# Graph kernel: degrees finished in three parts, y0 split between ACT and DVE, h written out

### What is the reference?

```python
# 50000 nodes of 64 features, 50000 edges sorted by dst
h = relu(layernorm(x))
deg = segment_sum(edge_weight, dst)
dinv = where(deg > 0, rsqrt(deg), 0)
w = dinv[src] * edge_weight * dinv[dst]
z, acc = h, h / 4
for _ in range(3):
    z = segment_sum(z[src] * w[:, None], dst)
    acc = acc + z / 4
x = x + acc
h = relu(layernorm(x))
x = x + attention_and_gru(h, edge_index, edge_attr_16, weights)   # second layer
```

### What does the change do?

The statistics are shared 47 to 9 in each chunk (XA), and DVE takes chunks 3 to 6 of them after the lists. Degrees are finished in three parts (tiles 0 to 119, 120 to 247, 248 to 391), each with its own transposes, matmuls and inverse roots, between the batches of one-hots. ACT's loop over h is written out; ACT then writes y0 of groups 0 to 22, DVE that of groups 23 to 48. The integer tables are made after y0.

```diff
-XA = 14
+XA = 9
+YA = 23
+PARTS = ((0, 120, 0, 4), (120, 248, 4, 5), (248, NT, 5, 7))
...
             for g in range(NC):
                 k = g % 4
-                sp.wait_ge(y_made, g + 1)
+                if g < YA:
+                    sp.wait_ge(y_act, GC * (g + 1))
+                else:
+                    sp.wait_ge(y_made, g + 1 - YA)
                 sp.dma_start(grouped(t_y[0], g), by_group(Y[k])).then_inc(y_first[k], 16)
...
             act.wait_ge(x_shaped, 1)
-            with act.Fori(0, NC) as t:
+            for c in range(NT):
+                S.activation(bigt[:, c, 0:D], bigt[:, c, 0:D], ACT.Relu, bias=shift[:, c:c + 1], scale=rstd[:, c:c + 1]).then_inc(h_done, 1)
+            act.wait_ge(h_done, NT)
+            for g in range(YA):
+                k = g % 4
+                for n, (a, b, _, _) in enumerate(PARTS):
+                    if a == g * GC:
+                        act.wait_ge(deg_ready, n + 1)
+                if g >= 4:
+                    act.wait_ge(y_first[k], 16 * (g // 4))
                 for i in range(GC):
-                    c = GC * t + i
-                    hc = big[:, bass.ds(c * W2, D)]
-                    S.activation(hc, hc, ACT.Relu, bias=shift[:, bass.ds(c, 1)], scale=rstd[:, bass.ds(c, 1)]).then_inc(h_done, 1)
+                    c = g * GC + i
+                    S.activation(Y[k][:, i * D:(i + 1) * D], bigt[:, c, 0:D], ACT.Copy, scale=dinv[:, c:c + 1]).then_inc(y_act, 1)
...
             for q in range(NQ):
+                if q in (77, 97):
+                    turn_degrees(q // 97)
+                if q in (81, 101):
+                    by_node(q // 101)
                 pe.wait_ge(deg_hot, q + 1)
...
-            for c in range(XC - 2):
+            for c in range(3):
                 shape_x(c)
...
-            for c in range(XC - 2, XC):
+            for c in range(3, XC):
                 shape_x(c)
...
+            def factors_of(n):
+
+                dve.wait_ge(deg_done, n + 1)
+                a, b = PARTS[n][0:2]
+                deg = ps[0][:, a:b]
...
+                link(v.tensor_tensor(dinv[:, a:b], r, dl, ALU.mult))
+                dve.sem_inc(deg_ready, 1)
+
+            def first_rows(g):
+
+                m = g % 4
+                dve.wait_ge(h_done, GC * (g + 1))
+                dve.wait_ge(y_first[m], 16 * (g // 4))
+                v.tensor_tensor(Y[m][:, :].rearrange("p (i w) -> p i w", w=D),
+                                bigt[:, g * GC:(g + 1) * GC, 0:D],
+                                dinv[:, g * GC:(g + 1) * GC].unsqueeze(2).to_broadcast([P, GC, D]), ALU.mult).then_inc(y_made, 1)
+
+            degree_hots(0, 76)
+            sum_degrees(0)
+            degree_hots(76, 80)
+            copy_degrees(0)
+            degree_hots(80, 84)
+            factors_of(0)
+            degree_hots(84, 96)
+            sum_degrees(1)
+            degree_hots(96, 100)
+            copy_degrees(1)
+            degree_hots(100, 104)
+            factors_of(1)
+            degree_hots(104, NQ)
+            sum_degrees(2)
+            copy_degrees(2)
+            early_rows = PARTS[1][1] // GC
+            for g in range(YA, early_rows):
+                first_rows(g)
+            factors_of(2)
+            for g in range(early_rows, NC):
+                first_rows(g)
```

More of the change, by code:

```diff
@@ L175, in build @@
         sel = [scr[0:RT, c * STEPS:(c + 1) * STEPS] for c in range(4)]
-        seln = [space[0:NQ, 4 * B * P + 4 * GW + k * NT:4 * B * P + 4 * GW + (k + 1) * NT] for k in range(B - 1)]
-        seln.append(hotf[3][0:NQ, NT + P // 2:2 * NT + P // 2])
-        degT = hotf[0][0:NQ, :]
+        in_block = [min(P, STEPS - k * P) for k in range(B)]
+        seln = [scr[:, (k + 1) * NT:(k + 2) * NT] for k in range(B)]
+        degT = work[:, 1536:1536 + B * P]
         x_junk = edge_s[:, 0:XA * D]
@@ L218, in build @@
         psT, psH, psE, psC = ps[0:2], ps[2:5], ps[5], ps[6]
-        ntc = sb("ntc", [NQ, B])
+        ntc = sb("ntc", [P, B])
         et_row = lst[0:1, 512:512 + STEPS]
@@ L245, in build @@
         x_stat = sem("x_stat")
-        deg_hot, deg_used, deg_summed, deg_turned, deg_copied, deg_done = [sem("deg_" + n) for n in (
-            "hot", "used", "summed", "turned", "copied", "done")]
+        deg_hot, deg_used, deg_moved, deg_turned, deg_done, deg_ready = [sem("deg_" + n) for n in (
+            "hot", "used", "moved", "turned", "done", "ready")]
+        y_act = sem("y_act")
         x_shaped, h_done, y_made, y_first = sem("x_shaped"), sem("h_done"), sem("y_made"), [sem(f"y_first{k}") for k in range(4)]
@@ L852, in _ @@
             for k in range(B):
-                mm = T.matmul(ps[7][0:NQ, k:k + 1], nt_row[0:1, k * NQ:(k + 1) * NQ], ones[0:1, 0:1], start=True, stop=True)
+                mm = T.matmul(ps[7][0:in_block[k], k:k + 1], nt_row[0:1, k * P:k * P + in_block[k]], ones[0:1, 0:1], start=True, stop=True)
             mm.then_inc(lists_used, 1)
@@ L857, in _, with turn_degrees, by_node @@
             pe.sem_inc(deg_used, 4)
+            def turn_degrees(n):
+                _, _, first, end = PARTS[n]
+                pe.wait_ge(deg_moved, 2 * n + 1)
+                for k in range(first, end):
+                    mm = T.transpose(ps[1 + n][0:in_block[k], (k - first) * P:(k - first + 1) * P], degs[:, k * P:k * P + in_block[k]], ident[:, :])
+                mm.then_inc(deg_turned, 1)
+            def by_node(n):
+                a, b, _, end = PARTS[n]
+                pe.wait_ge(deg_moved, 2 * n + 2)
+                for k in range(end):
+                    mm = T.matmul(ps[0][:, a:b], degT[0:in_block[k], k * P:(k + 1) * P], seln[k][0:in_block[k], a:b], start=k == 0, stop=k == end - 1)
+                mm.then_inc(deg_done, 1)
             for q in range(NQ):
+                if q in (77, 97):
+                    turn_degrees(q // 97)
+                if q in (81, 101):
+                    by_node(q // 101)
                 pe.wait_ge(deg_hot, q + 1)
@@ L863, in _ @@
                 mm.then_inc(deg_used, 1)
[L864 to L872, removed]
+            turn_degrees(2)
+            by_node(2)
             pe.wait_ge(tops_ready, 1)
@@ L1145, in _ @@
             dve.wait_ge(lists_used, 3)
-            link(v.tensor_copy(ntc[:, :], ps[7][0:NQ, 0:B]))
+            link(v.tensor_copy(ntc[:, 0:B - 1], ps[7][:, 0:B - 1]))
+            link(v.tensor_copy(ntc[0:in_block[B - 1], B - 1:B], ps[7][0:in_block[B - 1], B - 1:B]))
             for k in range(B):
-                link(v.tensor_scalar(seln[k][:, :], iota_s[0:NQ, 0:NT], ntc[:, k:k + 1], None, ALU.is_equal))
+                n = in_block[k]
+                link(v.tensor_scalar(seln[k][0:n, :], iota_s[0:n, 0:NT], ntc[0:n, k:k + 1], None, ALU.is_equal))
             link(v.tensor_copy(iota_nb, iota_n[:, :]))
             dve.sem_inc(lists_ready, 1)
-            for c in range(XC - 2, XC):
+            for c in range(3, XC):
                 shape_x(c)
@@ L1176, in _ @@
             dve.sem_inc(x_shaped, 1)
[L1178 to L1184, removed]
@@ L1185, in _, with degree_hots @@
-            dve.wait_ge(deg_used, NQ + 4)
-            parts3 = psum[:, 0:4 * STEPS].rearrange("p (s w) -> p s w", w=4)
[L1187 to L1190, removed]
+            def degree_hots(first, end):
+                with dve.Fori(first // 4, end // 4) as t:
+                    for k in range(4):
+                        q = 4 * t + k
+                        dve.wait_ge(deg_used, 4 * t + k + 1)
+                        v.tensor_tensor(hotb[k].rearrange("p (i w) -> p i w", w=P), iota_nb.unsqueeze(1).to_broadcast([P, B, P]),
+                                        drel_b[:, bass.ds(q * B, B)].unsqueeze(2).to_broadcast([P, B, P]),
+                                        ALU.is_equal).then_inc(deg_hot, 1)
@@ new lines, in _, with sum_degrees @@
+            parts3 = psum[:, 0:4 * STEPS].rearrange("p (s w) -> p s w", w=4)
+            def sum_degrees(n):
+                _, _, first, end = PARTS[n]
+                a, b = first * P, min(end * P, STEPS)
+                dve.wait_ge(deg_used, 4 + (b + B - 1) // B)
+                link(v.tensor_copy(degs[:, a:b], parts3[:, a:b, 2]))
+                link(v.tensor_tensor(degs[:, a:b], degs[:, a:b], parts3[:, a:b, 1], ALU.add))
+                link(v.tensor_tensor(degs[:, a:b], degs[:, a:b], parts3[:, a:b, 0], ALU.add))
+                dve.sem_inc(deg_moved, 1)
@@ new lines, in copy_degrees @@
+            def copy_degrees(n):
+                _, _, first, end = PARTS[n]
+                dve.wait_ge(deg_turned, n + 1)
+                full = [k for k in range(first, end) if in_block[k] == P]
+                link(v.tensor_copy(degT[:, full[0] * P:(full[-1] + 1) * P], ps[1 + n][:, 0:len(full) * P]))
+                if len(full) < end - first:
+                    link(v.tensor_copy(degT[0:in_block[end - 1], (end - 1) * P:end * P], ps[1 + n][0:in_block[end - 1], len(full) * P:(len(full) + 1) * P]))
+                dve.sem_inc(deg_moved, 1)
```

(15 more changed lines are left out.)

### Where does the old version spend its time?

How to read it: one execution, slowest core, us unless ns; L and a number is a source line. 1 busy time by engine, 2 the same in 40 slices (tenths; PEclk the granted TensorE clock), 3 DMA queues, 4 the chain that set the end, 5 groups by cost and what they waited for, 6 DMA issues and landing times.

```text
span 3480.3 us, 54513 instructions
## 1 busy us (share of the span) xinstructions
PE 2326.3 (67%) x11346; PEld 2069.5 (59%) x11347; DVE 2131.5 (61%) x6979; ACT 1192.2 (34%) x4176; POOL 2347.2 (67%) x2372
## 2 busy tenths in 40 slices
PE   3224777776787876677774667886767666666664
PEld 1214777775777775666673556775655555555553
DVE  6997555554555545998784222111777777777776
ACT  7860111111111111111114663112555554555553
POOL 0006777776777766777773777776677777777775
PEclk7555555555555555555555555555887788778777
DMA  7029222221222223774448999886111111111110
GB/s 158 1 76 146 53 50 53 50 53 43 50 53 50 54 56 95 211 211 136 140 143 237 260 260 228 205 211 141 22 25 24 23 24 25 24 24 25 25 23 16
DMA packets 457319, 322.25 MB, mean 93 GB/s; under 512 B 320145, under 2 KB 354446, under 8 KB 457138
## 3 DMA queue, kind: packets, MB, share of 16 engines
q1 hardware_dynamic: 243122, 176.17, 19.0%
q0 software_dynamic: 75328, 76.20, 12.1%
q10 hardware_dynamic: 138688, 68.17, 6.8%
HBM read 191.73 MB, written 136.45 MB: 94 GB/s over the span
## 4 chain that ended last, share of the span: by engine, by line
POOL 38%; issue 21%; DMA 19%; PE 6%; DVE 3%; SPq 2%; ACT 1%; POOLq 1%; ACTq 0%; DVEq 0%
POOL space L519 29%; POOL out_dram L523 9%; DMA space<-t_y,srct_i 7%; DMA space<-t_h 6%; PE psum L900 4%; DMA t_dst<-work 3%; DMA t_dst<-space 3%; PE psum L948 1%; DMA space<-t_dst,lst 1%; SPq L482 1%; DVE scr L1562 1%; SPq L480 1%; PE psum L995 0%; ACT space L782 0%; DVE scr L1553 0%
## 5 line engine op out<-in xcount | busy, mean ns | idle before, releaser
L519 POOL DMA_INDIRECT space<-t_y,srct_i x1176 | 1158.4, 985 | 604.6 <-issue 327.4
L900 PE MATMUL psum<-space 128*128 x4704 | 1089.9, 424 | 0.1
L900 PEld LDWEIGHTS psum<-space 128*128 128x128 f32 x4704 | 1028.8, 330 | 15.6 <-issue 0.2
L1398 DVE TENSOR_SCALAR space<-iota_n,drel,space 128x128 f32<-128x128 f32 x2352 | 643.9, 361 | 527.5 <-PE psum L902 519.0
L674 ACT ACTIVATE space<-psum,space 128x64 f32<-128x64 f32 x1176 | 257.4, 330 | 1360.4 <-PE psum L902 1360.3
L523 POOL DMA_INDIRECT out_dram<-scr,lst x392 | 417.3, 1064 | 139.1 <-issue 118.3
L519 POOL DMA_INDIRECT big<-t_xr,lst x392 | 387.1, 988 | 177.2 <-issue 133.2
L519 POOL DMA_INDIRECT space<-t_dst,lst x392 | 377.1, 962 | 119.5 <-issue 116.1
L948 PE MATMUL psum<-space 128*128 x1568 | 363.3, 425 | 0.0
L948 PEld LDWEIGHTS psum<-space 128*128 128x128 f32 x1568 | 342.8, 330 | 4.9
L976 PE MATMUL psum<-rhs,work 128*128 128x144 f32 x784 | 244.6, 409 | 150.9 <-ACT work L761 150.9
(11 more groups left out here) (383 smaller groups left out, 2943.7 us busy)
## 6 DMA issues: line engine op xcount, KB each, us to landing
t_y<-space ACTq DMA_DIRECT2D x147, 256.0 KB, 2.4
space<-t_h SPq DMA_DIRECT2D x113, 256.0 KB, 3.2
work<-t_y SPq DMA_DIRECT2D x98, 256.0 KB
space<-t_rel SPq DMA_DIRECT2D x112, 224.0 KB, 3.9
space<-t_y,srct_i POOLq DMA_INDIRECT x1176, 2.5
t_dst<-space ACTq DMA_DIRECT2D x57, 256.0 KB
t_dst<-work ACTq DMA_DIRECT2D x56, 256.0 KB, 4.0
t_y<-space SPq DMA_DIRECT2D x49, 256.0 KB, 2.1
```

Of the source, the lines that this page charges most:

```text
L519: pool.indirect_dma_start(out=dst_ap, out_offset=None, in_=table, in_offset=bass.IndirectOffsetOnAxis(ap=idx, axis=0)).then_inc(s, 16)
L900: T.matmul(acc[:, bass.ds(off[B + i], D)], hotf[m][:, i * P:(i + 1) * P], ring_w[:, bass.ds(off[i], D)], start=False, stop=False)
L1398: v.tensor_scalar(hotf[m][:, i * P:(i + 1) * P], iota_n[:, :], drel[:, c:c + 1], wst[:, c:c + 1], ALU.is_equal, ALU.mult).then_inc(s.hot, 1)
```

### What were the times without the change?

| | us |
|---|---|
| time, median of 3 runs (lowest to highest) | 3479.58 (3478.7 to 3489.2) |
| the profiled execution: its own time / its span | 3482.05 / 3480.3 |
| busy: PE / DVE / ACT / POOL | 2326.3 / 2131.5 / 1192.2 / 2347.2 |
| h on ACT (L656, 392 instructions), first to last start | 104.6 to 234.1 |
| first start of a y0 store by SP (L412), last start | 240.6, 276.7 |

### What did the forecast say?

The prediction took POOL's gathers to set the end, the first waiting for the last y0 store. ACT's copies to 276 us and DVE's groups to 299 us put it 22 us later: 3501 us, range 3487 to 3511.

### Faster or slower?

The edit cost 0.53% of the run time.

The changed kernel takes 3504.09 us (median of 8 runs, 3496.36 to 3508.68); the kernel before took 3485.72 us beside it (8 runs, 3474.79 to 3494.43; the first three of these are the 3479.58 us above). The ratio is 1.0053, with a 95% interval of 1.0037 to 1.0069: slower by about 18 us. The profiled execution's span is 3503.9 us against 3480.3 us.

The account below looks back on a forecast made before the run.

Parts of the forecast that it names:

- The first gather sets the end: POOL's gathers: first one issues at 279.77 us, after the last y0 store; delaying it delays the rest nearly one for one.
- Writing h out shortens nothing: ACT's h: written-out instructions cost 0.34 us each against 0.33 us in the loop, so h still lasts 130 us.
- h starts about 3 us sooner: Before ACT's h: DVE's 35 more statistics add 4.5 us, pauses of 2.9 and 3.65 us go; h ends near 231.5 us.
- Degrees in parts are ready before h and buy nothing: DVE's degrees: finished in parts, they are ready before h ends near 231.5 us, so they gain nothing.
- ACT's copies cost 0.24 us each and end at 276 us: ACT's y0: 184 copies at 0.24 us take 44.5 us, so group 22 is ready at 276 us.
- DVE waits for buffers until about 279 us, then ends near 299 us: DVE's y0: groups 23 to 26 wait for ACT's buffers; then 22 groups (16 us) and factor operations (about 4 us).
- First gather at about 302 us: POOL's first gather: issues at about 302 us after the change, 22 us later than before.
- The integer tables hide behind the first chunks of gathers: Start of the sweep: the tables, now behind y0 (about 8 us), are hidden by the first four chunks of gathers.
- The way to the other side: ACT's h at 0.24 us ends near 196 us; kernel about 3468 us; chance of faster by over 0.3% is 0.13.
- The sum: Delay of POOL's first gather: from 279.77 us to about 302 us, 22 us later, with 3501 us predicted for the kernel.

### Why was the prediction right?

The change made the kernel slower by 0.53% (1.0037 to 1.0069), 3485.72 to 3504.09 us. **The main cause is that ACT writes the first 23 of y0's 49 groups only after it has finished h, at 1.91 us a group where DVE takes 0.75 us, while DVE waits for their buffers.** ACT finished h at 231.0 us and DVE its degree work at 231.1 us; then ACT's 23 groups took 43.99 us, where DVE would have taken 17 us, and DVE stood idle for 40.32 us of them. That moved the first gather, with which POOL starts the three sweeps, from 279.77 to 301.80 us. With y0 given back to DVE, and all else of the change kept, the kernel took 3483.35 us where the kernel before took 3489.1 us, and the first gather came at 275.72 us. With the split put alone into the kernel before it took 3514.86 us, 25.8 us more than the kernel before.

The four buffers are filled and stored in the order of the groups, so DVE's groups stand behind ACT's. If DVE had had buffers and a store order of its own, its 26 groups and the last part's factors (about 24 us, an estimate from 0.75 us a group and 4.6 us) would have fitted beside ACT's 44 us, and y0 would have ended near 275 us, against 276.67 us in the kernel before. No run tried this.

Point by point:

- **The first gather sets the end.** It was said that a later first gather delays the rest nearly one for one. Against the kernel before, the gather moved by +22.0 us with the change, -4.1 us with all of y0 back on DVE, +27.8 us with the split alone and -14.4 us with h made of scaled copies; the median time moved by +18.4, -5.8, +25.8 and -12.3 us. The three sweeps last 1550.9 us from first to last gather before, and 1551.0, 1550.9, 1553.5 and 1553.9 us in these four.
- **Writing h out shortens nothing.** It was said to stay at 130 us, by other written-out instructions with the same operands. The loop took 129.90 us, the written-out form 129.92 us.
- **h starts about 3 us sooner**, as DVE does more statistics (4.5 us) but loses two pauses (6.6 us). It started 3.5 us sooner (101.11 against 104.63 us). The two terms give only 2.1 us; the rest was not in the sum: DVE's statistics began 0.5 us sooner, the pause before the third chunk was 0.6 us shorter, and ACT's last pause before h was 0.3 us shorter.
- **Degrees in parts are ready before h and buy nothing.** The parts' factors ended at 193.2 and 219.7 us, h at 231.0 us. With DVE writing all of y0, y0 starts at 231.31 instead of 239.91 us. Of these 8.6 us, 3.2 us come from one-hots that start sooner, and 5.4 us from the parts and from the integer tables moved behind y0, which no run separates. The third part's factors (4.6 us) then stand between the groups, and 4.05 us are left at the first gather. "Buy nothing" was thus true of the change as made, as ACT took up y0 at 231.06 us although the first factors had been there since 193.2 us. Without the split, a gain in the time is not shown: the ratio's interval (0.9971 to 1.0004) reaches past 1.
- **ACT's copies cost 0.24 us each and end at 276 us.** They cost 0.239 us, 43.99 us together against 44.5 us forecast, and ended at 275.05 us.
- **DVE waits for buffers until about 279 us, then ends near 299 us.** It waited until 271.45 us for group 23, had group 26 done at 277.9 us, and ended at 298.74 us: 1.1 us less of waiting than forecast and 0.9 us more of work, 0.6 us of it in the third part's factors (4.6 us against about 4).
- **First gather at about 302 us.** It issued at 301.80 us.
- **The integer tables hide behind the first chunks of gathers.** The sweep's one-hots started 8.8 us behind the first gather instead of 0.6 us, and still ACT's first work in the sweep came 27.9 us behind it instead of 28.3 us.
- **The way to the other side** was that h might run at a scaled copy's 0.24 us; then h would end at 196 us, ACT's groups at 242 us (196 and 44.5 make 240.5), DVE's at 265 us, and the kernel would gain about 12 us. It did not happen. When h was made of such copies (without the shift and the relu) it ended at 194.6 us, ACT's groups at 238.6 us and DVE's at 262.3 us, and the kernel took 3476.79 us, 12.3 us less than the kernel before. So the split is not bad in itself: its worth hangs on h's 130 us.

The sum is best seen at the first gather, where it was 22 us and came out as 22.03 us. In the time the median grew by 18.4 us (interval of the ratio: 13 to 24 us), and single runs of one kernel lie up to 20 us apart. The predicted 3501 us was 3479.58 + 22. The kernel before took 3485.72 us over eight runs, so the start of that sum was 6.1 us too low, and its rise was 3.6 us too high. That the level came out only 3 us off is partly luck.

The pace of h is the number on which all of this turned, and in these traces it goes with the operands per partition. Each line gives the shortest, the median and the longest duration in ns. L638 (before) is a copy without such an operand, L645 (before) a square with a bias, L670 (after) a copy with a scale, L659 (after) h, a relu with both:

```profile
L638 ACT ACTIVATE big<-big x98: 238/240/256, 27.6 to 81.6; 128x64 f32<-128x64 f32 x98
L645 ACT ACTIVATE space<-big,space x98: 331/332/348, 31.5 to 86.7; 128x64 f32<-128x64 f32 x98
L670 ACT ACTIVATE space<-big,scr x184: 332/332/347, 231.1 to 274.7; 128x64 f32<-128x64 f32 x184
L659 ACT ACTIVATE big<-big,space x392: 423/437/443, 101.1 to 230.6; 128x64 f32<-128x64 f32 x196
```

With one operand an instruction comes every 239 ns, with two every 331 ns. Copy and square last equally long with one operand, but no instruction here is a relu with one or a copy with two, so a share of the relu in h's 331 ns is not ruled out. The Trainium skill, page "ScalarE: Activation LUTs", section "What ACT_TABLE_LOAD costs", says that each per-partition pointer operand adds about 93 ns to an ACTIVATE, and that neighbours overlap by about 93 ns. The trace agrees: 331 less 239 is 92 ns, and a duration of 332 ns at a pace of 239 ns is an overlap of 93 ns.

### What carries over to other kernels?

Before work is moved to a second engine, ask when that engine is free and what one item costs there, not how idle it is over the whole span: ACT was busy for a third of the span, but without a pause from 101 us until h was done at 231 us, and its groups took 1.91 us where DVE takes 0.75 us. If both engines write into one ring of buffers that is stored in order, the slower one in front sets the pace, and the faster one waits out its turn. Making an input ready earlier (the first degrees at 193 us) is worth nothing while its consumer is busy elsewhere (ACT until 231 us); with h shortened to end at 194.6 us, the same order of work made the kernel 12.3 us faster than the kernel before.

### What did the runs show of the hardware?

- A loop with computed addresses cost ACT nothing: 392 instructions with four computed operands each took 129.90 us in the loop and 129.92 us written out. The register operations of the loop (735 of them, about 70 ns each, so 1.05 us of the 2.65 us of a pass) ran beside the instructions. The Trainium skill, page "Runtime: NRT & Kernel Launch", section "Instruction fetch mechanics", says that a taken branch stalls the fetch when its target is outside the current window of two pages, and names this as one reason why kernels prefer full unrolling where possible. For this loop of eight instructions a pass, the two traces show no such stall.
- A scaled copy of 64 columns comes every 0.239 us when it reads from SBUF (184 in 43.99 us), and a little faster when it reads from PSUM, as in the sweeps: 8 in 1.75 us with the last one lasting 0.33 us, so about 0.203 us each. The runs do not say why.
- One-hots on DVE ran at 1.00 us each (76 in 76.23 us) beside ACT's h, as in the kernel before (67 in 67.21 us), and DVE stood idle for 0.2 to 0.4 us before each of the six later pieces into which they are now cut.
